# Last expert stage of a transformer-like tower: half of its tokens sorted by expert through DRAM, the other half left dense

## The chip, the cores and the metric

The kernel runs on one core of one Trainium2 chip. The metric is the device time of one execution in microseconds (us). Three timed executions are given for the kernel before; their median is the reference.

## What is computed

The reference is a tower of token embedding, four attention layers and four expert layers on 64 x 256 = 16384 tokens of width 64. The change touches the last expert layer alone. Its part of the reference, cut:

```python
def _L3_ffn_ref(x, gate_w, gate_b, w1, w2, w3):       # x: layer norm of h
    logits = jnp.einsum('bsd,de->bse', x, gate_w) + gate_b
    probs = jax.nn.softmax(logits, axis=-1)           # 16 experts
    top_probs, top_idx = jax.lax.top_k(probs, 2)
    top_probs = top_probs / jnp.sum(top_probs, axis=-1, keepdims=True)
    dispatch = jnp.sum(jax.nn.one_hot(top_idx, n_experts) * top_probs[..., None], axis=-2)
    h1 = jnp.einsum('bsd,edh->bseh', x, w1)           # 64 -> 128
    h2 = jnp.einsum('bsd,edh->bseh', x, w2)
    hidden = jax.nn.silu(h1) * h2
    expert_out = jnp.einsum('bseh,eho->bseo', hidden, w3)   # 128 -> 64
    return jnp.einsum('bseo,bse->bso', expert_out, dispatch)
h = h + _L3_ffn_ref(_layernorm(h), ...)
```

All experts are written out for all tokens, but only the two with the highest gate have a weight other than zero.

## The kernel before

A tensor of all tokens lies in SBUF as 128 partitions x 128 tiles x 64 (`g.H` the sum that runs through the tower, `g.X` a scratch tensor). `g.XT` is the normed input turned: 64 features in the lower and 64 in the upper half of the partitions, so that two tiles of tokens share a column range. Each stage is a `Stage` (line 58) with its own tiles and semaphores; it ends in a barrier of all engines, and every engine has its own program in it, in the order in which it is written. Engines wait for each other by semaphores alone.

The last layer consists of four stages, called in `forward` (line 3466):

- `turned_norm` (line 425, names `ln_f...`) normalizes `g.H` and turns the result into `g.XT`.
- `route` (line 690, names `routd_...`) has PE compute the 16 logits of each token, and DVE the softmax, the two best experts and their weights (`ratio_steps`, line 807: two turns of maximum, comparison, first index). `GateSplit` (line 767) splits the gates into three bf16 parts and has PE turn them into `g.GT`. Meanwhile SP loads the expert weights (`ExpertTables`, line 838, names `expd_in_...`).
- `experts` (line 885, names `expd_...`) is dense: 16 blocks of 1024 tokens, and for each block all 16 experts in turn, which makes 256 units. In a unit PE multiplies the tokens by W1 (`first`, tile `hp`), by W2 (`second`, tile `h2`), spreads the gate of this expert over 128 partitions (`gate`, tile `gp`) and multiplies the hidden values of the unit before by W3 into a sum over experts (`out`, tile `yp`). ACT computes the Silu of `hp`, DVE the two products (lines 1041 and 1046). After 16 experts ACT moves the block's sum (line 997), PE turns it (line 968), and DVE adds it to `g.H` (`add`, line 1028).
- `store` (line 1079) writes `g.H` to the output.

The order on PE is written by hand:

```python
for u in range(NU):
    gate(u)
    if gated and u:
        out(u - 1)
    if u + 1 < NU:
        first(u + 1)
        if gated:
            second(u + 1)
```

The second expert layer (`sequence_experts`, line 2135, names `expb_...`) is not changed, but it is used below for prices: it routes whole sequences, so that each tile of 256 tokens is computed with two experts only, whose weights POOL gathers from DRAM by an indirect DMA per tile (line 2190). There, 64 tiles follow each other with eight halves of matmuls each for the hidden values (line 2217) and for the output (line 2230) and a turn (line 2238). Other uses of indirect DMAs are a scatter of 128 DMAs in a row (line 2877) and gathers beside busy engines (line 3031).

Of the kernel before, what the change touches and what calls it, by code (L numbers as in the profile page):

```python
# [689 lines left out]
def route(nc, g, name, Wr, br, E, ahead, probs=False):  # L690

    with Stage(nc, name) as st:
# [9 lines left out]
        if probs:  # L702
            rsum, mx = st.sb("rsum", [P, TILES]), st.sb("mx", [P, TILES])
            shifted, exped = st.sem("shifted"), st.sem("exped")
        hot, tmp = g.X[:, :, 0:E], g.X[:, :, E:2 * E]
        gates = GateSplit(nc, g, st, E, tmp)
        with nc.Block() as block:
# [21 lines left out]
            def _(v):  # L729
# [8 lines left out]
                if probs:  # L738
                    link(nc.vector.tensor_reduce(mx[:], L, AX.X, ALU.max))
                    nc.vector.tensor_tensor(L, L, bc(mx[:], 2, E), ALU.subtract).then_inc(shifted, 1)  # L740
                    v.wait_ge(exped, 1)
                    link(nc.vector.reduce_sum(rsum[:], L, AX.X))
                    link(nc.vector.reciprocal(rsum[:], rsum[:]))
                    link(nc.vector.tensor_tensor(L, L, bc(rsum[:], 2, E), ALU.mult))
                    parts["pool"] = ratio_steps(nc, v, link, st, L, G, E, hot, tmp)
                else:
                    vec, parts["pool"], parts["act"] = top2_steps(nc, v, link, st, L, G, E, hot, tmp)
                    vec()
# [8 lines left out]
            @block.scalar  # L757
            def _(act):
                if probs:
                    act.wait_ge(shifted, 1)  # L760
                    nc.scalar.activation(L, L, ACT.Exp).then_inc(exped, 1)
                else:
                    parts["act"](act)
                gates.scalar(act)


class GateSplit:


    def __init__(self, nc, g, st, E, scratch):  # L770
        self.nc, self.g, self.E = nc, g, E
        self.g3 = g.GT[:, TOKENS // 2:].rearrange("p (t c) -> p t c", c=D)
        self.rest = scratch
# [17 lines left out]
    def tensor(self, pe):  # L791
        pe.wait_ge(self.split, 1)
        for c in range(TILES // 16):
# [7 lines left out]
    def scalar(self, act):  # L801
        for c in range(TILES // 16):
# [4 lines left out]
def ratio_steps(nc, v, link, st, L, G, E, hot, tmp):  # L807

    N = L.shape[1]
    rev = st.sb("rev", [P, E])  # L810
    best, r, total = (st.sb(x, [P, N]) for x in ("best", "r", "total"))
    made = st.sem("rev_made")
    v.wait_ge(made, 1)
    for turn in range(2):
        link(nc.vector.tensor_reduce(best[:], L, AX.X, ALU.max))
        link(nc.vector.tensor_tensor(hot, L, bc(best[:], 2, E), ALU.is_equal))
        link(nc.vector.tensor_tensor(tmp, hot, bc(rev[:], 1, N), ALU.mult))
        link(nc.vector.tensor_reduce(r[:], tmp, AX.X, ALU.max))
        link(nc.vector.tensor_tensor(hot, bc(rev[:], 1, N), bc(r[:], 2, E), ALU.is_equal))
        if turn == 0:  # L820
            link(nc.vector.tensor_tensor(G, hot, bc(best[:], 2, E), ALU.mult))
            link(nc.vector.tensor_copy(total[:], best[:]))
            link(nc.vector.scalar_tensor_tensor(L, hot, -4.0, L, ALU.mult, ALU.add))
        else:
            link(nc.vector.tensor_tensor(hot, hot, bc(best[:], 2, E), ALU.mult))
            link(nc.vector.tensor_tensor(G, G, hot, ALU.add))
# [58 lines left out]
def experts(nc, g, name, tables, target=None, hide=0, measure=False):  # L885
# [9 lines left out]
    with Stage(nc, name) as st:  # L895
# [15 lines left out]
        with nc.Block() as block:  # L911
# [101 lines left out]
            def _(v):  # L1013
# [22 lines left out]
                for u in range(NU):  # L1036
# [12 lines left out]
                    if e == 3 and i:  # L1049
                        add(i - 1)  # L1050
# [2481 lines left out]
```

## Time and profile before

| what | value |
|---|---|
| timed executions | 7834.65, 7845.01, 7849.28 us, median 7845.01 us |
| profiled execution | 7871.51 us, its span 7869.7 us |
| busy in the span | PE 71%, DVE 64%, ACT 33%, POOL 25% |
| mean granted TensorE clock | 0.837 |
| 7228 to 7432 us (inside the last expert stage) | PE busy 204.00 of 204 us, DVE 158.75, ACT 67.82, POOL 0 |

The profiled execution is 26.5 us above the median, outside the three timed ones. A row of the timeline gives the start of a piece of work in us from the start of the span, its length, the engine, the line of the kernel, the operation with out<-in, and in brackets the idle time before it and what ended it. A granted clock of 1.00 is the full 2.4 GHz, 0.50 is 1.2 GHz.

### The profile page before, as it was taken

How to read it: one execution, taken by the hardware profiler on the slowest of the kernel's cores; microseconds unless marked ns; L12 is line 12 of the kernel's file. 1: busy time of each engine (PE TensorE's matmuls, PEld its weight loads, DVE VectorE, ACT ScalarE, POOL GpSimd, SP SyncE). 2: the span in 40 equal slices, each digit the busy share in tenths (PEclk: the TensorE clock that was granted, in tenths of full speed). 3: DMA queues.
4: the chain of work that ended last, by engine and by line, in shares of the span. 5: the costliest groups of instructions: out<-in, count | busy, mean ns of one | idle time of the engine just before them, and what ended most of it. 6: DMA issues, size and time to landing. Idle time of an engine off the chain costs nothing. (4 is left out here: it accounts for less than half of the span.)

```text
span 7869.7 us, 109019 instructions
## 1 busy us (share of the span) xinstructions
PE 5574.5 (71%) x41259; PEld 3595.2 (46%) x41259; DVE 5064.5 (64%) x8887; ACT 2618.9 (33%) x4350; POOL 1990.9 (25%) x1992
## 2 busy tenths in 40 slices
PE   5769698563579998147676676676676078959998
PEld 3632366442346665135455555555554026833332
DVE  6879898875368887135465555564565266767776
ACT  3534333332246665012222222222222033223332
POOL 0010100035750000544434434444443601010000
PEclk7879899765689999578788788888787588969999
DMA  0200001132100000111111111111110100000000
GB/s 14 65 5 11 25 24 32 37 109 31 16 12 2 2 2 7 34 19 29 23 27 28 23 27 28 23 28 28 24 30 22 11 1 3 3 14 1 1 1 22
DMA packets 186693, 165.52 MB, mean 21 GB/s; under 512 B 87754, under 2 KB 167795, under 8 KB 184499
## 3 DMA queue, kind: packets, MB, share of 16 engines
q1 hardware_dynamic: 128814, 126.99, 5.6%
q0 software_dynamic: 57472, 32.64, 3.7%
q8 instruction: 275, 4.51, 0.2%
q14 instruction: 120, 0.98, 0.0%
q10 hardware_dynamic: 12, 0.39, 0.0%
HBM read 87.17 MB, written 50.67 MB: 18 GB/s over the span
## 5 line engine op out<-in xcount | busy, mean ns | idle before, releaser
L3043 PE MATMUL edges_bank<-part_room,hot_room 128*128 128x512 f32 x7168 | 1825.4, 418 | 1053.7 <-issue 536.0
L3043 PEld LDWEIGHTS edges_bank<-part_room,hot_room 128*128 128x128 f32 x7168 | 1446.9, 204 | 1432.2 <-issue 764.6
L3031 POOL DMA_INDIRECT XT<-gat_node_table,edges_idx x1152 | 1158.9, 1006 | 1485.6 <-DVE edges_inp_s L3198 1142.8
L3064 ACT COPY XT<-edges_bank 128x512 f32<-128x512 f32 x896 | 516.6, 600 | 2009.4 <-DMA gat_dst_table<-gat_a_dst 1048.0
L3134 DVE TENSOR_SCALAR hot_room<-edges_lanes,edges_nodes 128x512 fp32r<-128x512 f16 x896 | 384.3, 491 | 1178.9 <-DMA gat_dst_table<-gat_a_dst 1144.8
L3152 DVE COPY_PREDICATED XT<-edges_tabs_p,XT 128x1024 f32<-128x1024 int32 (+3 forms) x896 | 633.5, 707 | 41.0 <-DVE edges_acc_s L3200 7.3
L1005 ACT ACTIVATE expd_act_out<-expd_hp 128x1024 f32<-128x1024 f32 x256 | 261.9, 1023 | 526.0 <-PE expd_hp L927 526.0
L1041 DVE TENSOR_TENSOR expd_act_out<-expd_act_out,expd_h 128x1024 f32<-128x1024 f32 x256 | 312.6, 1221 | 185.9 <-ACT expd_act_out L1005 185.9
L1474 ACT ACTIVATE GT<-attc_sct 128x1024 f32<-128x1024 f32 x256 | 262.1, 1024 | 496.6 <-PE attc_sct L1394 309.3
L1460 ACT ACTIVATE GT<-attc_sc,attc_nm 128x256 f32<-128x256 f32 x1024 | 399.6, 480 | 82.3 <-DVE attc_nm L1526 69.2
L1525 DVE TENSOR_REDUCE attc_mx<-attc_sc 128x4 f32<-128x1024 f32 x256 | 313.2, 1224 | 160.3 <-PE attc_sc L1383 96.2
L1383 PE MATMUL attc_sc<-XT,attc_tT 64*128 64x256 f32 x2048 | 308.9, 422 | 127.3 <-ACT GT L1460 94.6
L1046 DVE TENSOR_TENSOR expd_hid<-expd_act_out,expd_gp 128x1024 f32<-128x1024 f32 x256 | 312.4, 1220 | 8.8
L1394 PE MATMUL attc_sct<-attc_tT,XT 64*128 64x256 f32 x2048 | 283.6, 396 | 41.6 <-issue 23.0
L1530 DVE TENSOR_REDUCE attc_rs<-GT 128x4 f32<-128x1024 f32 x256 | 310.2, 1212 | 1.4 <-ACT GT L1460 1.4
L505 POOL TENSOR_TENSOR ln_f_xn<-H,ln_f_mean 128x1024 f32<-128x1024 f32 x4 | 11.4, 2847 | 1170.4 <-DVE ln_f_shift L542 1170.4
L1404 PE MATMUL attc_op<-GT,attc_xB 128*64 128x256 f32 x2048 | 290.4, 402 | 15.4 <-ACT GT L1481 5.8
L1383 PEld LDWEIGHTS attc_sc<-XT,attc_tT 64*128 64x128 f32 x2048 | 191.6, 196 | 232.6 <-issue 177.9
L927 PE MATMUL expd_hp<-XT,expd_in_w 64*128 64x512 f32 x1024 | 290.6, 644 | 2.4 <-PEq L82 2.1
L959 PE MATMUL expd_yp<-expd_hid,expd_in_w 128*64 128x512 f32 x1024 | 276.2, 618 | 1.5 <-DVE expd_hid L1046 1.5
L927 PE MATMUL expd_h<-XT,expd_in_wg 64*128 64x512 f32 x1024 | 263.3, 591 | 0.0
L1394 PEld LDWEIGHTS attc_sct<-attc_tT,XT 64*128 64x128 f32 x2048 | 214.0, 198 | 66.6 <-issue 23.8
(767 smaller groups left out, 9335.7 us busy)
## 6 DMA issues: line engine op xcount, KB each, us to landing
edges_lanes<-gat_places SPq DMA_DIRECT2D x224, 128.0 KB
gat_states<-GT SPq DMA_DIRECT2D x32, 768.0 KB
XT<-gat_node_table,edges_idx POOLq DMA_INDIRECT x1152
expert_pairs<-in_L_ffn_W_dram SPq DMA_DIRECT2D x48, 256.0 KB
XT<-XT SPq DMA_DIRECT2D x32, 256.0 KB
XT<-XT SPq DMA_DIRECT2D x64, 128.0 KB
XT<-XT SPq DMA_DIRECT2D x128, 64.0 KB
gat_starts<-nodes_zeros SPq DMA_DIRECT2D x4, 1088.0 KB
```

Of the source, the lines that this page charges most:

```text
L927: m = nc.tensor.matmul(bank[:, odd, :], w[half, e, :], g.XT[half, i * U:(i + 1) * U], start=True, stop=True)
L1041: nc.vector.tensor_tensor(act_out[:, u % 2], act_out[:, u % 2], h2[:], ALU.mult).then_inc(product_ready, 1)
L1046: nc.vector.tensor_tensor(hid[:, u % 2], act_out[:, u % 2], gp[:], ALU.mult).then_inc(hid_full, 1)
L1383: m = nc.tensor.matmul(sc[(0, 1, 1, 0)[hp]][:, n, a * S:(a + 1) * S], tT[half, b % NB, hp, a * P:(a + 1) * P], x(b, half), start=True, sto ...
L1394: m = nc.tensor.matmul(sct[:, n, j * S:(j + 1) * S], x(b, half)[:, j * P:(j + 1) * P], tT[half, b % NB, hp, :], start=True, stop=True)
L1460: m = nc.scalar.activation(prob[:, hp % 2, n, a, :], sc[(0, 1, 1, 0)[hp]][:, n, a * S:(a + 1) * S], ACT.Exp, bias=nm[:, b % 2, n, hp, a:a ...
L1525: link(vec.tensor_reduce(best, sc[(0, 1, 1, 0)[hp]][:].rearrange("p n (a s) -> p n a s", s=S), AX.X, ALU.max))
L3031: nc.gpsimd.indirect_dma_start(out=rows[:, k, c, :], out_offset=None, in_=q.t_table, in_offset=bass.IndirectOffsetOnAxis(ap=idx[:, k, c:c ...
L3043: m = nc.tensor.matmul(banks[t % BANKS][:], hot[:, (k * GROUPS + j) % 2, b, t, :], parts[:, p, b].rearrange("p u c -> p (u c)"), start=b = ...
L3064: nc.scalar.copy(fetched[:, (k * GROUPS + j) % 2, t].rearrange("p u c -> p (u c)"), banks[t % BANKS][:]).then_inc(fetched_in, 1)
L3134: m = vec.tensor_scalar(hot[:, (k * GROUPS + j) % 2, b], lanes[:, j], nodes[:, b:b + 1], None, ALU.is_equal)
L3152: vec.copy_predicated(half(0, w), taken(s, w), half(w, 2 * w)).then_inc(halved, 1)
```

## The change

Half of the tokens of the last layer, the tiles 64 to 127, are no longer computed with all 16 experts. The routing stage also counts, for these 8192 tokens with two experts each, how many choose each expert, and gives each of the 16384 pairs a slot: the slots of one expert lie together and are rounded up to tiles of 256. At most 79 such tiles are needed, and 79 are always computed. SP also fills the slots in DRAM with zeros, and builds a table in DRAM with the three weights of an expert side by side.

Then three stages follow where one was. The first is the dense stage over the first 4 blocks (64 units); meanwhile POOL scatters the rows of the second half of the tokens to their slots, with 128 indirect DMAs. The second, `sorted_experts` (names `exps_...`), runs over the 79 tiles: SP loads 256 rows, POOL gathers the weights of the tile's expert, PE turns the rows, DVE moves them, PE multiplies by W1 and W2, ACT computes the Silu, DVE the product, PE multiplies by W3, ACT moves the result, SP stores it. The third is the dense stage again over the next 4 blocks (names `expe_...`); meanwhile POOL fetches the results back with 128 indirect DMAs, and every 8 units DVE weighs those of 8 tiles of tokens and adds them to `g.H` (`collect.add`). The norm before now keeps its result in `g.X`.

```diff
-    turned_norm(nc, g, "ln_f3", g.H, known=True)
+    turned_norm(nc, g, "ln_f3", g.H, keep=g.X, known=True)
     with Stage(nc, "expd_in") as kept:
         tables_d = ExpertTables(nc, kept, I["L3_ffn_w1"], I["L3_ffn_w3"], Wg=I["L3_ffn_w2"])
-        route(nc, g, "routd", I["L3_ffn_gate_w"], I["L3_ffn_gate_b"], 16, probs=True, ahead=tables_d)
-        experts(nc, g, "expd", tables_d, target=g.H)
+        sort = ExpertSort(nc, g, kept, I["L3_ffn_w1"], I["L3_ffn_w2"], I["L3_ffn_w3"])
+        route_sorted(nc, g, "routd", I["L3_ffn_gate_w"], I["L3_ffn_gate_b"], sort, ahead=tables_d)
+        experts(nc, g, "expd", tables_d, target=g.H, blocks=4, spread=sort)
+        sorted_experts(nc, g, "exps", sort)
+        experts(nc, g, "expe", tables_d, target=g.H, first_block=4, blocks=4, collect=sort)
+SORTED, SLOTS_TILE, COLLECT = TILES // 2, 2 * P, 8
+class ExpertSort:
...
+        self.COUNT = 2 * SORTED * P // SLOTS_TILE + E - 1
...
+    def sync(self, sp):
...
+        sp.dma_start(self.rows_in.rearrange("(p n) d -> p n d", p=P), bc(self.zeros, 1, n)).then_inc(self.cleared, 16)
+        for half in (slice(0, D), slice(D, P)):
+            sp.dma_start(rows[:, half, 0:P], W1).then_inc(self.built, 16)
+            sp.dma_start(rows[:, half, P:2 * P], W2).then_inc(self.built, 16)
+        sp.dma_start(rows[:, :, 2 * P:], W3).then_inc(self.built, 16)
...
+    def scatter(self, pool):
+        pool.wait_ge(self.cleared, 16)
+        for t in range(SORTED):
+            for c in range(2):
+                self.nc.gpsimd.indirect_dma_start(
+                    out=self.rows_in, out_offset=bass.IndirectOffsetOnAxis(ap=self.slot[:, t, c:c + 1], axis=0),
+                    in_=self.g.X[:, TILES - SORTED + t, :], in_offset=None).then_inc(self.scattered, 16)
...
+    def add(self, v, link, k, target):
...
+        v.wait_ge(self.fetched[k], 256)
+        link(vec.tensor_tensor(y, y, bc(self.gate[:, t, :], 3, D), ALU.mult))
+        link(vec.tensor_tensor(y[:, :, 0, :], y[:, :, 0, :], y[:, :, 1, :], ALU.add))
+        link(vec.tensor_tensor(x, x, y[:, :, 0, :], ALU.add))
+def route_sorted(nc, g, name, Wr, br, sort, ahead):
...
+                v.wait_ge(ranked, 1)
+                link(vec.tensor_copy(tot, pl[:, 1].rearrange("p t e -> p e t")))
...
+                link(vec.tensor_tensor_scan(flat[0], flat[1], flat[2], 0.0, ALU.mult, ALU.add))
...
+def sorted_experts(nc, g, name, sort):
+    COUNT = sort.COUNT
+    NX, NW, NY, NH = 6, 6, 4, 3
+    LAG = NX + 4
...
+                sp.wait_ge(sort.scattered, 16 * 2 * SORTED)
+                for i in range(COUNT + LAG):
+                    if i < COUNT:
+                        if i >= NX:
+                            sp.wait_ge(x_turned, i - NX + 1)
+                        sp.dma_start(xs[:, i % NX], rows_in[i]).then_inc(loaded[i % NX], 16)
+                    k = i - LAG
+                    if k >= 0:
+                        sp.wait_ge(y_moved, k + 1)
+                        sp.dma_start(rows_out[k], ys[:, k % NY]).then_inc(stored[k % NY], 16)
...
+                for j in range(COUNT):
+                    if j >= NW:
+                        pool.wait_ge(used, j - NW + 1)
+                    nc.gpsimd.indirect_dma_start(
+                        out=chosen[:, j % NW, :], out_offset=None, in_=sort.weights,
+                        in_offset=bass.IndirectOffsetOnAxis(ap=sort.weight_row[:, j:j + 1], axis=0)).then_inc(gathered[j % NW], 16)
...
+                turn(0)
+                for i in range(COUNT + 2):
+                    if i + 1 < COUNT:
+                        turn(i + 1)
+                    if i < COUNT:
+                        hidden(i)
+                    if i >= 2:
+                        out(i - 2)
...
-def experts(nc, g, name, tables, target=None, hide=0, measure=False):
+def experts(nc, g, name, tables, target=None, hide=0, measure=False, first_block=0, blocks=None, spread=None, collect=None):
...
+            @block.gpsimd
+            def _(pool):
+                if spread is not None:
+                    spread.scatter(pool)
+                if collect is not None:
+                    collect.fetch(pool)
...
                     if e == 3 and i:
                         add(i - 1)
+                    if collect is not None and u and u % COLLECT == 0:
+                        collect.add(v, link, u // COLLECT - 1, target)
...
                 add(NB - 1)
+                if collect is not None:
+                    for k in range((NU - 1) // COLLECT, SORTED // 8):
+                        collect.add(v, link, k, target)
```

On PE, in the last layer, one unit followed the other, 256 of them; so it stood in the kernel before (`expd_hp0` and `expd_h2` are the banks of the first two products, `expd_gp` the gates, `expd_yp` the sum):

```order
L927 MATMUL expd_hp0<-XT,expd_in_w 128x512 x2
L927 MATMUL expd_h2<-XT,expd_in_wg 128x512 x2
L945 MATMUL expd_gp<-GT,expd_in_pick 128x512 x2
L959 MATMUL expd_yp<-expd_hid,expd_in_w2 64x512 x2
L927 MATMUL expd_hp0<-XT,expd_in_w 128x512 x2
```

Between the two dense stages of 64 units each, PE now has 79 tiles in the stage with names `exps_`, of which the first stand so (`exps_pt` is the turned input, `exps_hp` the two hidden products side by side, `exps_yp` the result):

```order
L1103 MATMUL exps_pt1<-ident,XT 128x128
L1112 MATMUL exps_hp0<-exps_xT,exps_chosen 128x128 x4
L1121 MATMUL exps_yp0<-exps_chosen,exps_hid 128x64 x2
L1103 MATMUL exps_pt0<-ident,XT 128x128
L1112 MATMUL exps_hp1<-exps_xT,exps_chosen 128x128 x4
L1121 MATMUL exps_yp1<-exps_chosen,exps_hid 128x64 x2
```

A tile has a turn, four products of 128 columns and two of 64, and no matmul for the gates; 128 of the 256 units of eight products are gone.

On POOL the stages of the last layer were nearly empty before; these rows are those from the norm to the end:

```order
L505 TENSOR_TENSOR ln_f_xn<-H,ln_f_mean 128x1024
L507 TENSOR_TENSOR ln_f_xn<-ln_f_xn,ln_f_rstd 128x1024
L479 UNCONDITIONAL_BRANCH
L81 ISA
L751 UNCONDITIONAL_BRANCH
L832 IOTA routd_rev 128x16
L779 MEMSET GT 128x4096
L872 MEMSET expd_in_pick 128x1024
L879 AFFINE_SELECT expd_in_pick<-expd_in_pick 128x2048 x6
```

Now the scatter stands in the first dense stage, the gathers of weights in the sorted one, and the fetch in the second dense one (L81 is the barrier between stages):

```order
L878 DMA sorted_in<-X,expd_in_slot 20224x64 x128
L1198 UNCONDITIONAL_BRANCH
L81 ISA
L1087 UNCONDITIONAL_BRANCH
L1093 DMA exps_chosen<-expert_rows,expd_in_weight_row 128x320 x79
L1071 UNCONDITIONAL_BRANCH
L81 ISA
L1204 UNCONDITIONAL_BRANCH
L886 DMA X<-sorted_out,expd_in_slot 128x64 x128
```

The engine whose queue was empty in these stages now holds 335 indirect DMAs, and each of the three stages ends only when its share of them is issued.

On DVE, in the second dense stage, three more instructions stand behind the second product of every eighth unit; these are the rows around the first place:

```order
L1335 TENSOR_TENSOR expe_act_out<-expe_act_out,expe_h 128x1024
L1340 TENSOR_TENSOR expe_hid<-expe_act_out,expe_gp 128x1024
L895 TENSOR_TENSOR X<-X,expd_in_gate 128x1024
L896 TENSOR_TENSOR X<-X 128x8x64
L897 TENSOR_TENSOR H<-H,X 128x512
L1335 TENSOR_TENSOR expe_act_out<-expe_act_out,expe_h 128x1024
```

Before, the first product of the next unit (L1041) followed the second product directly, with nothing in between but one addition to H per block.

## Rows read from the trace of the kernel before

**Rows 1.** Windows: us, busy PE, PEld, DVE, ACT, POOL, clock, DMA share, GB/s.
```profile
6925.00:7024.00 99.00, 34.31 (x320) 32.87 (x320) 56.96 (x32) 10.35 (x10) 16.06 (x8) 0.52 0.17 27
...
7228.00:7432.00 204.00, 204.00 (x916) 64.63 (x914) 158.75 (x133) 67.82 (x68) 0.00 (x0) 1.00 0.00 1
```

**Rows 2.** Timeline, one unit of the last expert stage.
```profile
7121.97 1.13 PE L927 MATMUL expd_hp<-XT,expd_in_w 64*128 64x512 f32 x4
7122.31 1.22 DVE L1046 TENSOR_TENSOR expd_hid<-expd_act_out,expd_gp 128x1024 f32<-128x1024 f32 x1
...
7122.93 1.02 PE L927 MATMUL expd_h<-XT,expd_in_wg 64*128 64x512 f32 x4
...
7124.10 1.08 PE L959 MATMUL expd_yp<-expd_hid,expd_in_w 128*64 128x512 f32 x4
7124.20 1.22 DVE L1041 TENSOR_TENSOR expd_act_out<-expd_act_out,expd_h 128x1024 f32<-128x1024 f32 x1 [0.67 <-ACT expd_act_out L1005]
```

**Rows 3.** Line 1046: count, ns min/median/max, first and last start.
```profile
L1046 DVE TENSOR_TENSOR expd_hid<-expd_act_out,expd_gp x256: 1220/1220/1223, 7030.7 to 7842.2; 128x1024 f32<-128x1024 f32 x128
```

**Rows 4.** Timeline, first and last work of the dense stage, and the store.
```profile
7024.84 2.08 PE L927 MATMUL expd_hp<-XT,expd_in_w 64*128 64x512 f32 x4 [2.07 <-PEq L82]
...
7845.95 0.69 DVE L1028 TENSOR_TENSOR H<-H,expd_yt 128x512 f32<-128x512 f32 x1 [2.51 <-PE expd_yt L968]
7847.78 14.24 SPq L1089 DMA_DIRECT2D out_dram<-H  x4
```

**Rows 5.** Timeline, the routing stage from the first maximum on.
```profile
6969.92 2.29 DVE L815 TENSOR_REDUCE routd_best<-routd_L 128x128 f32<-128x2048 f32 x1
...
7013.54 1.23 DVE L789 CAST GT<-X 128x2048 bf16<-128x2048 f32 x1
...
7020.17 3.76 ACT L804 COPY GT<-routd_gt 128x1024 bf16<-128x1024 bf16 x4 [0.21 <-PE routd_gt L798]
```

**Rows 6.** Groups by line and form: a scan on DVE (busy us, mean ns).
```profile
L3200 DVE TENSOR_TENSOR_SCAN edges_acc_s<-edges_decay,edges_inp_s 128x1300 f32<-128x1300 f32 x32 | 91.7, 2867 | 1.1
```

**Rows 7.** Timeline, a tile of the second expert layer at full clock.
```profile
1715.76 0.71 PE L2217 MATMUL expb_hp<-XT,expb_chosen 64*128 64x128 f32 x8
...
1716.40 0.66 PE L2230 MATMUL expb_yp<-expb_hid,expb_chosen 128*64 128x128 f32 x8
1716.52 0.84 ACT L2262 ACTIVATE expb_hid<-expb_hp,expb_sel 128x256 f32<-128x256 f32 x2 [0.40 <-PE expb_hp L2217]
...
1716.99 0.33 PE L2238 MATMUL expb_yt<-ident,expb_yT 128*128 128x128 f32 x1
...
1717.25 0.72 PE L2217 MATMUL expb_hp<-XT,expb_chosen 64*128 64x128 f32 x8
```

**Rows 8.** Timeline, the same layer at its start, two tiles at half clock.
```profile
1578.09 1.23 PE L2217 MATMUL expb_hp<-XT,expb_chosen 64*128 64x128 f32 x8
...
1580.70 1.23 PE L2217 MATMUL expb_hp<-XT,expb_chosen 64*128 64x128 f32 x8
```

**Rows 9.** Windows of the second expert layer.
```profile
1566.00:1580.00 14.00, 10.11 (x69) 7.78 (x69) 7.87 (x17) 5.90 (x13) 8.05 (x8) 0.50 0.39 105
...
1640.00:1680.00 40.00, 28.88 (x195) 20.34 (x193) 21.45 (x37) 13.69 (x35) 10.39 (x11) 0.54 0.45 139
...
1690.00:1700.00 10.00, 9.89 (x113) 7.11 (x111) 10.00 (x26) 6.27 (x18) 6.99 (x6) 1.00 0.44 119
```

**Rows 10.** Timeline, matmuls of another stage with 128x128 weights and 64 columns.
```profile
6880.41 0.66 PE L1955 MATMUL attd_r<-attd_wp,attd_oT 128*128 128x64 f32 x4
```

**Rows 11.** Line 2877, a scatter of 128 indirect DMAs on POOL, nothing beside it.
```profile
L2877 POOL DMA_INDIRECT gat_starts<-gat_a_dst,gat_start_row x128: 963/969/1022, 3206.5 to 3370.9; - x128
```

**Rows 12.** Timeline of POOL, a gather in a stretch with DVE 100% busy.
```profile
1695.08 1.29 POOL L2190 DMA_INDIRECT expb_chosen<-expert_pairs,expb_idx  x1 [0.30 <-issue]
```

**Rows 13.** Timeline, the SP queue under a loaded stretch.
```profile
1639.67 12.86 SPq L2501 DMA_DIRECT2D XT<-XT  x21
```

More of the change, by code:

```diff
@@ L792, in tensor @@
         pe.wait_ge(self.split, 1)
-        for c in range(TILES // 16):
+        for c in range(self.tiles // 16):
             if c >= 2:
@@ L801, in scalar @@
     def scalar(self, act):
-        for c in range(TILES // 16):
+        for c in range(self.tiles // 16):
             act.wait_ge(self.turned, c + 1)
             self.nc.scalar.copy(self.g.GT[:, c * 8 * P:(c + 1) * 8 * P], self.pt[c % 2][:]).then_inc(self.moved, 1)
[L807 to L826, printed above, removed]
-            link(nc.vector.tensor_tensor(total[:], total[:], best[:], ALU.add))
-    link(nc.vector.reciprocal(total[:], total[:]))
-    link(nc.vector.tensor_tensor(G, G, bc(total[:], 2, E), ALU.mult))
-    def pool_part(pool):
-        nc.gpsimd.iota(rev[:], pattern=[[-1, E]], base=E, channel_multiplier=0,
-                       allow_small_or_imprecise_dtypes=True).then_inc(made, 1)
-    return pool_part
 class ExpertTables:
@@ L882, in gpsimd, with __init__, clear, fetch @@
                 pool.wait_ge(self.picked, done)
-def experts(nc, g, name, tables, target=None, hide=0, measure=False):
+class ExpertSort:
+    def __init__(self, nc, g, st, W1, W2, W3):
+        self.nc, self.g = nc, g
+        self.sources = W1, W2, W3
+        self.E = E = W1.shape[0]
+        self.COUNT = 2 * SORTED * P // SLOTS_TILE + E - 1
+        self.slot = st.sb("slot", [P, SORTED, 2], I32)
+        self.gate = st.sb("gate", [P, SORTED, 2])
+        self.weight_row = st.sb("weight_row", [P, self.COUNT], I32)
+        self.zeros = g.stats[:].rearrange("p t s -> p (t s)")[:, 0:D]
+        self.rows_in = nc.dram_tensor("sorted_in", [self.COUNT * SLOTS_TILE, D], F32).ap()
+        self.rows_out = nc.dram_tensor("sorted_out", [self.COUNT * SLOTS_TILE, D], F32).ap()
+        self.weights = nc.dram_tensor("expert_rows", [E * P, 5 * D], F32).ap()
+        self.built, self.blank, self.cleared, self.scattered, self.own = (
+            st.sem(n) for n in ("rows_built", "blank", "rows_cleared", "scattered", "sort_own"))
+        self.fetched = [st.sem(f"fetched{k}") for k in range(SORTED // 8)]
+    def sync(self, sp):
+        W1, W2, W3 = self.sources
+        rows = self.weights.rearrange("(e p) f -> e p f", e=self.E)
+        sp.wait_ge(self.blank, 1)
+        n = self.COUNT * SLOTS_TILE // P
+        sp.dma_start(self.rows_in.rearrange("(p n) d -> p n d", p=P), bc(self.zeros, 1, n)).then_inc(self.cleared, 16)
[3 more added lines that the diff above has]
+        sp.dma_start(rows[:, :, 2 * P:], W3).then_inc(self.built, 16)
+    def clear(self):
+        self.nc.gpsimd.memset(self.zeros, 0.0).then_inc(self.blank, 1)
+    def scatter(self, pool):
[5 more added lines that the diff above has]
+                    in_=self.g.X[:, TILES - SORTED + t, :], in_offset=None).then_inc(self.scattered, 16)
+    def fetch(self, pool):
+        back = self.g.X[:].rearrange("p (t c) d -> p t c d", c=2)
+        for t in range(SORTED):
+            for c in range(2):
+                self.nc.gpsimd.indirect_dma_start(
+                    out=back[:, t, c, :], out_offset=None, in_=self.rows_out,
+                    in_offset=bass.IndirectOffsetOnAxis(ap=self.slot[:, t, c:c + 1], axis=0)).then_inc(self.fetched[t // 8], 16)
+    def add(self, v, link, k, target):
+        vec, t = self.nc.vector, slice(8 * k, 8 * k + 8)
+        y = self.g.X[:].rearrange("p (t c) d -> p t c d", c=2)[:, t]
+        x = target[:, TILES - SORTED + 8 * k:TILES - SORTED + 8 * k + 8, :]
+        v.wait_ge(self.fetched[k], 256)
+        link(vec.tensor_tensor(y, y, bc(self.gate[:, t, :], 3, D), ALU.mult))
+        link(vec.tensor_tensor(y[:, :, 0, :], y[:, :, 0, :], y[:, :, 1, :], ALU.add))
+        link(vec.tensor_tensor(x, x, y[:, :, 0, :], ALU.add))
```

258 lines of the change are left out of this document (230 added, 28 removed).

## The prediction

> **What bounds the kernel now.** First I read the windows of the last layer. A row gives the length of the window, the busy time of each engine with its instructions, the granted clock (1.00 is 2.4 GHz, 0.50 is 1.2 GHz), the DMA share and the rate. In a window of 204 us inside the dense stage PE is busy in all 204 at clock 1.00, DVE in 159, ACT in 68, POOL and DMA in none [rows 1]. So PE sets the time there, and POOL and the DMA queues are free. In the routing stage PE is busy in only 34 of 99 us and the granted clock is 0.52 [rows 1]. Then I read one unit in the timeline: the next W1 product starts after the W3 product, and the two products on DVE take 1.22 us each, after which DVE is idle for 0.67 us [rows 2]. The second DVE product starts 256 times, first at 7030.7 and last at 7842.2 us [rows 3]: 811.5 / 255 = 3.182 us per unit, with the block ends in it. The whole dense stage lasts from 7024.84 to 7846.64 us [rows 4], 821.8 us, so 821.8 - 256 x 3.182 = 7.2 us are its filling and draining. The change attacks this stage, 10% of the kernel.
>
> **What it removes.** Of 256 units 128 remain, in two stages of 64: 128 x 3.182 = 407.3 us gone.
>
> **What it adds.** (1) The second dense stage has its own 7.2 us. Two more changes of stage cost 1.1 us each (7846.64 to 7847.78 [rows 4]), 2.3 us.
>
> (2) The sorted stage: 79 tiles. Its tile on PE is nearly that of the second expert layer: the four hidden products have the same form there, which lists them as eight instructions, 0.64 us from their start to the next work at full clock; the turn 0.26; and a whole tile 1.49 us (1715.76 to 1717.25 [rows 7]). The two W3 products have 128x128 weights and 64 columns, as in another stage, where four instructions take 0.66 us, some 0.6 to the next work [rows 10]. Sum 0.64 + 0.6 + 0.26 = 1.5 us. Other engines per tile: ACT's Silu over 256 columns is half of the 0.84 us in [rows 7], and a move of 128 less than that; DVE has 384 columns; both under 1 us. SP issues a load and a store per tile, at 12.86 / 21 = 0.61 us each [rows 13]: 1.22 us. POOL issues a gather per tile, 1.29 to 1.59 us ([rows 11, 12], below). The transfers are 164 KB of weights and twice 66 KB of tokens; where DMA moved 119 GB/s its share was 0.44 [rows 9], so some 270 GB/s when full (an estimate), 295 KB in 1.1 us. All are near or below 1.5, and none is far below. The other end is the same layer at half clock: 1578.09 to 1580.70, 2.61 us per tile [rows 8]. Between 1.5 and 2.6 I take 1.7, by the row at full clock: where PE works without gaps the clock was 1.00 (last window of [rows 9]), and the 0.2 are for waits, since a tile here waits for three transfers instead of one. 79 x 1.7 = 134.3 us. Its start: of the first 14 us of the second expert layer PE was busy in 10.1, all at clock 0.50 [rows 9]. That makes 4 us of waiting for the first gather, and four tiles at 2.6 us, 4 us more than at full clock. For the end I take 6, near the dense stage's 7.2, as a last store has to land. In all 148.3 us.
>
> (3) Adding the results: 8 times three DVE instructions, of 1024, 512 and 512 columns: 1.22 + 0.68 + 0.68 = 2.6 us [rows 2, 4]. Behind them stands the next unit's first product, for which PE's W2 product of the unit after waits. DVE's idle 0.67 us per unit and a little slack of PE absorb about 1.1 of it, so 1.5 us reach PE, and PE, with no gap of its own, never gains them back: 7 x 1.5 + 2.6 for the last, which has nothing beside it, is 13 us. Bounds: 3, if slack takes all but the last, and 21, if none.
>
> (4) Routing. From the first maximum to the last cast it took 44.9 us (6969.92 to 7014.77), then 9.2 us of turns and copies until 7023.93 [rows 5]. With half of the gates dense, many operations of 2048 columns (2.29 us [rows 5]) become one or two of 1024 (1.22 [rows 2]); counted through the new order I get 38.8 us. Behind the last cast DVE now has a tail: a scan of 1024 (2.2 ns per column [rows 6], 2.3 us), four operations of 1024 (5.0), two of 2048 (4.6), two of 1264 (3.0), a memset and a dozen small ones (3.1): 18 us, beside which the turns are hidden. 38.8 + 18 - 44.9 - 9.2 = +3 us. The norm's new place costs nothing: its tiles only no longer wait for buffers.
>
> (5) What I cost at nothing. SP's clearing of 5.2 MB and building of 2.6 MB: the whole output, 4.2 MB, is issued in 14.24 us [rows 4], so some 30 us in a stage of 99 [rows 1]; the loads of the dense stage stand ahead of them. The scatter: 128 indirect DMAs at (3370.9 - 3206.5) / 127 = 1.29 us [rows 11], 166 us, hidden behind a dense stage of 64 x 3.182 + 7.2 = 210.8 us. Beside a DVE busy all the time one took 1.29 + 0.30 = 1.59 us [rows 12]; then 204 us, still covered. The cover ends at 210.8 / 128 = 1.65 us. The fetch must bring 16 per 8 units: 20.7 us, at worst 25.4, against 25.5 us. If either lasts longer, it is exposed.
>
> At this point a rule of the Trainium skill speaks against the change. "SBUF — State Buffer", section "SBUF: two separate sides", says that a DMA issued by GpSimd stalls while VectorE holds the port pair that both share, with an example of 620 ns alone and 3100 ns beside a copy. By 3.1 us per DMA the scatter and the fetch would each outlast their stage by 186 us, and the sum would be 7983 us. The trace shows a hold of some 0.3 us, not of 2.5 [rows 11, 12].
>
> **The sum.** -407.3 + 7.2 + 2.3 + 148.3 + 13 + 3 = -233.5 us. The profiled execution took 7871.5 us, 26.5 above the median of the three timed ones; 7638 against it, and 7845 - 234 = **7611 us** against the median.
>
> **Rivals.**
>
> A slow tile. PE waits in each tile for a load, a gather or a store, and stays at half clock: the middle of the second expert layer had PE busy in 28.9 of 40 us at clock 0.54 [rows 9]. For it: SP, POOL and DMA are all within 30% of PE's 1.5 us. Against it: there the waits came from another chain, as gathers at full clock kept up [rows 7]. 79 x 2.6 instead of 1.7 adds 71 us: 7682. Chance 0.22.
>
> POOL outlasts its cover a little. At 2.0 us per indirect DMA, 45 us of the scatter and as many of the fetch are exposed: 7701. For it: 1.59 is near 1.65. Against it: 1.59 needed a DVE busy all the time on two operands in SBUF, while a unit leaves it idle for 0.67 us and reads one operand from PSUM. Chance 0.05.
>
> The other side: POOL gets through only while DVE is idle, which in the dense stage is once per unit [rows 2]. Then an indirect DMA takes 3.18 us, the scatter 407 and the fetch as much, 196 us each beyond the cover, and the kernel is slower: 7611 + 393 = 8004. It decides from 2 x (128 x t - 210.8) = 234 on, t = 2.56 us. The rule of the Trainium skill told above ("SBUF — State Buffer", "SBUF: two separate sides") would make this case likely. Against it stands the 1.29 us in [rows 12], beside a DVE without any idle time. Chance 0.04.
>
> That the change doesn't do what it says I can exclude: the order shows 64 + 79 + 64 units, and the 79 don't depend on the routing.
>
> **Numbers.** My forecast has 0.68, the rivals 0.22, 0.05 and 0.04; 0.01 is left for no change. A measurement of this kernel can tell about 0.2%, 16 us. My case alone: 79 x 1.5 us and adding for 3 us give 7585, and the median's own spread of 10 makes it 7575; upward a tile of 2.0 us gives 7635. The range goes up to the slow tile's 7682 and 8 more: 7575 to 7690. Faster 0.95, same 0.01, slower 0.04.
>
> **What would show it.** Right: the two dense stages at 3.18 us per unit, 211 and some 224 us; the sorted stage near 148 us, PE busy in most of it at a clock near 1.00; POOL's scatter done some 40 us before the first dense stage ends; DVE never waiting for a fetch. Wrong: a clock near 0.5 in the sorted stage, with PE waiting for DMA, or SP's or POOL's queue without a gap in it; a dense stage that ends with POOL alone at work; a routing stage longer by more than 10 us, if SP's queue holds up its end.

## The result and the profile after

The changed kernel takes 7963.27 us (median of 8 runs, 7960.12 to 7973.99), the kernel before 7842.35 us (8 runs, 7834.33 to 7859.7): ratio 1.0155, 95% interval 1.0144 to 1.0166. It is 121 us slower where 234 less were forecast. The profiled execution took 7939.66 us (span 7938.0). From the start of the routing stage to the last addition are 1041 us (6873.6 to 7914.6), before 922 (6924.5 to 7846.6): the loss, 119 us, lies in the last layer.

Windows of the last layer after the change: length, busy time of PE, PEld (its weight loads), DVE, ACT and POOL with the number of instructions, granted clock, DMA share, GB/s. They are to be read against [rows 1].

```profile
7000.00:7140.00 140.00, 27.18 (x58) 5.62 (x56) 9.77 (x8) 4.10 (x4) 104.07 (x110) 0.50 0.07 25
7160.00:7340.00 180.00, 177.76 (x784) 55.62 (x785) 137.04 (x114) 57.65 (x58) 0.00 (x0) 0.99 0.00 1
7360.00:7520.00 160.00, 160.00 (x862) 130.44 (x863) 47.37 (x133) 43.28 (x133) 62.38 (x66) 0.50 0.43 123
7560.00:7690.00 130.00, 22.50 (x48) 4.74 (x46) 7.33 (x6) 4.10 (x4) 98.33 (x105) 0.50 0.14 27
```

The first and the fourth window lie in the two dense stages while POOL issues its indirect DMAs: in the first, DVE runs 8 instructions, which are four units, in 140 us; 140 us of the old stage held 44 units. The second window is the first dense stage after POOL's last DMA, at the old pace. The third is the sorted stage: PE is never idle, and at half clock.

By source line: POOL's two loops, and the second DVE product of the first dense stage (count, ns min/median/max, first and last start). The last is to be read against [rows 3].

```profile
L878 POOL DMA_INDIRECT sorted_in<-X,expd_in_slot x128: 954/959/1062, 6979.2 to 7142.4; - x128
...
L886 POOL DMA_INDIRECT X<-sorted_out,expd_in_slot x128: 940/945/948, 7539.9 to 7698.5; - x128
...
L1340 DVE TENSOR_TENSOR expd_hid<-expd_act_out,expd_gp x64: 1220/1220/1223, 6984.6 to 7336.8; 128x1024 f32<-128x1024 f32 x64
```

POOL itself is never held: a DMA takes 0.96 us in the scatter, 0.95 in the fetch. But the 64 products that needed 63 x 3.182 = 200 us now spread over 352.

The timeline of one unit in that stretch, with POOL's other rows and the weight loads left out:

```profile
7038.00 1.02 ACT L1299 ACTIVATE expd_act_out<-expd_hp 128x1024 f32<-128x1024 f32 x1 [33.26 <-remote]
...
7038.68 0.96 POOL L878 DMA_INDIRECT sorted_in<-X,expd_in_slot  x1 [0.30 <-issue]
...
7039.08 2.08 PE L1221 MATMUL expd_hp<-XT,expd_in_w 64*128 64x512 f32 x4 [19.63 <-issue]
...
7049.27 1.22 DVE L1335 TENSOR_TENSOR expd_act_out<-expd_act_out,expd_h 128x1024 f32<-128x1024 f32 x1 [32.39 <-remote]
...
7050.55 2.08 PE L1221 MATMUL expd_h<-XT,expd_in_wg 64*128 64x512 f32 x4 [9.39 <-issue]
...
7054.87 1.22 DVE L1340 TENSOR_TENSOR expd_hid<-expd_act_out,expd_gp 128x1024 f32<-128x1024 f32 x1 [4.38 <-remote]
...
7056.15 0.61 PE L1239 MATMUL expd_gp<-GT,expd_in_pick 64*128 64x512 bf16 x2 [3.52 <-issue]
...
7056.69 1.98 PE L1253 MATMUL expd_yp<-expd_hid,expd_in_w 128*64 128x512 f32 x4
...
7077.20 1.02 ACT L1299 ACTIVATE expd_act_out<-expd_hp 128x1024 f32<-128x1024 f32 x1 [38.18 <-remote]
```

Read who answers whom, and how fast. ACT ends at 7039.02 and PE starts at 7039.08; DVE ends at 7050.49 and PE starts at 7050.55: toward PE 0.06 us. But the W1 product started at 7039.08 for 2.08 us, and the ACT that needs it starts at 7077.20, 36 us after its end. What waits for a matmul waits long; what PE waits for comes at once. "remote" in a kernel on one core means that the profile found no instruction that ends near the release. PE's ends are modelled, so whether the product itself is late or only the signal that it is done is not to be seen. The distances tell more. From DVE at 7049.27 to DVE at 7054.87 are 5.6 us, and between the products that the two wait for lie two matmul instructions (the gate's). On to ACT at 7077.20 are 22.3 us and eight matmuls (W3's and the next W1's). From ACT at 7038.00 to DVE at 7049.27 are 11.3 us and four. Each time it is 2.8 us per matmul, and 14 of them make the unit's 39.2 us: as if one matmul were let through every 2.8 us.

The timeline of a tile of the sorted stage:

```profile
7431.16 1.23 PE L1112 MATMUL exps_hp<-exps_xT,exps_chosen 64*128 64x128 f32 x8
...
7432.31 1.11 PE L1121 MATMUL exps_yp<-exps_chosen,exps_hid 128*128 128x64 f32 x4
...
7433.22 0.42 PE L1103 MATMUL exps_pt<-ident,XT 128*128 128x128 f32 x1
...
7433.57 1.23 PE L1112 MATMUL exps_hp<-exps_xT,exps_chosen 64*128 64x128 f32 x8
```

A tile takes 2.41 us, with one PE instruction directly behind the other and no wait between them. That is near the 2.61 us at half clock of [rows 8], not the 1.49 at full clock of [rows 7].

### The profile page after: what moved, and what is told of

The parts are those of the page before. It is cut to its first block and busy times, and to the rows that moved or that the text cites. A ratio compares the mean times of both kernels' runs of the same rounds, so it can differ in the third digit from the quotient of the medians.

```text
span 7938.0 us, 108022 instructions
## 1 busy us (share of the span) xinstructions
PE 5356.0 (67%) x40434; PEld 3600.8 (45%) x40434; DVE 4835.1 (61%) x8833; ACT 2530.9 (32%) x4368; POOL 2315.2 (29%) x2332
## 3 DMA queue, kind: packets, MB, share of 16 engines
q14 instruction: 124, 1.02, 0.0%
## 5 line engine op out<-in xcount | busy, mean ns | idle before, releaser
L2065 ACT ACTIVATE X<-attb_r 128x2048 f32<-128x2048 f32 x64 | 120.2, 1878 | 268.8 <-PE attb_r L2022 268.8
L2361 DVE TENSOR_TENSOR X<-attd_r,attd_decay 128x2048 f32<-128x2048 f32 x64 | 146.6, 2291 | 81.9 <-PE attd_r L2264 81.9
L1703 PEld LDWEIGHTS attc_op<-GT,attc_xB 128*64 128x64 f32 x2048 | 132.1, 139 | 136.1 <-issue 103.0
L1335 DVE TENSOR_TENSOR expd_act_out<-expd_act_out,expd_h 128x1024 f32<-128x1024 f32 x64 | 78.2, 1221 | 182.7 <-remote 136.7
L1335 DVE TENSOR_TENSOR expe_act_out<-expe_act_out,expe_h 128x1024 f32<-128x1024 f32 x64 | 78.1, 1221 | 177.5 <-remote 120.6
```

Source lines behind the costliest of these rows:

```text
L1703: m = nc.tensor.matmul(op[half, 0:S], xB[:, b % NB, j, (2 * hp + n) * D:(2 * hp + n + 1) * D], probT[:, hp % 2, n, j, :], start=hp + j == ...
```

## The experiments

For the dense stages the theory "rate" says: indirect DMAs that POOL issues one every 1.26 us, more than about a dozen in a row, hold back what waits for TensorE. Its rivals are the traffic of small rows ("traffic"), POOL and VectorE keeping each other from SBUF ("shared port"), and the way POOL issues any DMA. For the sorted stage there are two theories: the tiles' own narrow products lose the clock ("thin stream"), or the clock was lost at the change of stage and does not come back ("lost at the stage change").

**paced.** POOL waits for the stage's units between its DMAs, in scatter and fetch alike:

```diff
+ def pace(n):
+     u, second = divmod(n - 8, 2)
+     if u >= 0:
+         pool.wait_ge(hid_full if second else act_done, u + 1)
  for t in range(SORTED):
      for c in range(2):
+         pace(2 * t + c)
          self.nc.gpsimd.indirect_dma_start(
```

> The change, but POOL may issue only two of its 128 scatters (first dense stage) and of its 128 fetches (second) for each unit of the stage, the one after the SiLU of a unit, the other after its gated product; the first eight go ahead. Same DMAs, same bytes, same stages. Theory 'rate': POOL's indirect DMAs one every 1.26 us, a dozen and more in a row, are what holds the matmuls' results back; at two per 3.18 us (1.6 us each, the pace of expb, where nothing was held) the dense stages go back to 211 and 224 us, the whole to 7963 - 151 - 151 = about 7660 us. Theory 'traffic': the 128 x 128 rows of 256 bytes cost about 1.2 us of stage per DMA however they are spaced: no gain, 7960. Theory 'shared port' (POOL and VectorE keep each other from SBUF): VectorE is as busy as before in each unit, so little gain, 7900 or more, and POOL's DMAs would grow beyond 0.96 us.

Measured: 7670.46 us, ratio 0.9793 (0.9773 to 0.9812) to the kernel before (7838.52 beside it). By source line:

```profile
L879 POOL DMA_INDIRECT sorted_in<-X,expd_in_slot x128: 952/957/1065, 7012.4 to 7214.8; - x128
...
L1347 DVE TENSOR_TENSOR expd_hid<-expd_act_out,expd_gp x64: 1220/1220/1222, 7017.7 to 7225.9; 128x1024 f32<-128x1024 f32 x64
```

The same DMAs are issued over 202 us instead of 163, and the products take 208 us instead of 352. So it is not the traffic, since the bytes are the same, and not the port, since VectorE was busy in 149 of 204 us (7012 to 7216), POOL's DMAs kept their 0.96 us, and the loss was gone. The rate is left, or the fact that POOL now waits for the units of its stage.

**extra_indirect, extra_half_rows, extra_spaced_short, extra_spaced_long, extra_plain_pool, extra_plain_sp.** The kernel before with 128 DMAs that nobody needs beside its dense stage:

```diff
+ for k in range(128):
+     nc.gpsimd.indirect_dma_start(
+         out=spare, out_offset=bass.IndirectOffsetOnAxis(ap=row[:, k:k + 1], axis=0),
+         in_=g.X[:, k % TILES, :], in_offset=None).then_inc(copied, 16)
...
+     nc.gpsimd.memset(idle[:], 0.0).then_inc(numbered, 1)
+     pool.wait_ge(numbered, k + 2)
...
+     nc.gpsimd.dma_start(spare[k * P:(k + 1) * P, :], g.X[:, k % TILES, :]).then_inc(copied, 16)
```

Five of the six are timed once, extra_indirect twice. The first piece is extra_indirect; extra_half_rows takes `row[0:D]` and `g.X[0:D]` in it. The second stands behind each DMA in the two spaced runs, with `idle` of 128 x 32 (short) or 128 x 256 (long). The third replaces the first in extra_plain_pool, and on SP's queue in extra_plain_sp.

> The kernel before, and POOL issues 128 indirect scatters (128 rows of 256 bytes each) one after the other beside its one dense stage of 407 us, into a DRAM array that nothing reads. Theories 'rate' and 'traffic': the stage is some 150 us longer, as each of the two dense stages of the change was, so about 7842 + 150 = 7990 us, and TensorE's results come late only while POOL issues. If the stall of the change came of something else in it (the half stages, the sorted layout of the slots, the collect adds), nothing happens: 7842 to 7850.

> The kernel before with the 128 extra indirect scatters beside its dense stage, each with 64 rows instead of 128. Theory 'rows' (what fills up is filled by the row, 101 of them each us): half as many rows, and if POOL then issues a DMA in 0.8 us, the stall lasts as long as POOL issues, some 85 to 95 us of it lost: about 7925 us; none at all if POOL's DMA takes as long as with 128 rows, since 51 rows per us are fewer than at the paced 80. Theory 'DMAs' (each indirect DMA costs its 1.18 us whatever its rows): 7990.

> The kernel before with the 128 extra indirect scatters of 128 rows, and between two of them POOL sets a tile of 128 x 32 to zero and waits for that alone: a spacing of about 1.45 us by estimate (1.26 + 0.13 and the wait), without a wait for another engine. Theory 'rate': the loss is below 151 us; whether it is gone at this spacing is open (0 to 120 us): 7840 to 7960. If the paced kernel lost nothing because POOL waited for the stage's own units, and not because of its pace: 150 us, 7990.

> The same with a tile of 128 x 256: a spacing of about 1.65 us, above the 1.6 of the paced kernel. Theory 'rate': nothing is lost, 7835 to 7850 us. If it was the waiting for the stage's units that helped: 150 us, 7990.

> The kernel before, and POOL issues 128 plain DMAs (not indirect; the same 128 rows of 256 bytes to DRAM) one after the other beside its one dense stage. If it is POOL's way of issuing that delays the matmuls (POOL writes every row's descriptors itself), the stage is longer again, by 100 us or more where the DMAs follow each other as closely as 1.26 us. If it is the indirect form (addresses taken from a table), nothing happens: 7830 to 7850.

> The kernel before, and SP's queue issues the same 128 plain DMAs one after the other beside the dense stage; POOL does nothing. Theory 'rate of POOL': no other engine is held, 7830 to 7850 us. Theory 'traffic' (16384 rows of 256 bytes to DRAM, now as fast as SP can issue them): the stage is longer, by about 150 us if each DMA costs what POOL's cost.

Measured. Spacing is the time from the first to the last of the 128 DMAs, over 127; the stretch is that from the first to the last of the 256 second DVE products, 811.5 us in [rows 3].

| run | spacing, us | stretch, us | lost, us | whole, us | before beside it |
|---|---|---|---|---|---|
| extra_half_rows | 1.20 | 966.7 | 155.2 | 8028.57 | 7878.61 |
| extra_indirect | 1.29 | 963.4 | 151.9 | 7989.49, ratio 1.0201 (1.0171 to 1.0232) | 7838.52 |
| extra_spaced_short | 1.42 | 933.8 | 122.3 | 8012.49 | 7878.61 |
| extra_spaced_long | 1.59 | 811.5 | 0.0 | 7886.99 | 7878.61 |
| extra_plain_pool | 0.55 | 811.5 | 0.0 | 7828.60 | 7839.27 |
| extra_plain_sp | 0.50 | 811.5 | 0.0 | 7840.06 | 7839.27 |

The whole of a single run is less sure than the stretch, which is read within one trace.

By source line, extra_indirect, extra_spaced_long and extra_plain_pool, in this order:

```profile
L927 POOL DMA_INDIRECT spare<-X,expd_row x128: 955/962/1043, 7002.1 to 7165.5; - x128
...
L1061 DVE TENSOR_TENSOR expd_hid<-expd_act_out,expd_gp x256: 1220/1221/1223, 7007.1 to 7970.5; 128x1024 f32<-128x1024 f32 x128
```

```profile
L928 POOL DMA_INDIRECT spare<-X,expd_row x128: 957/964/1045, 7040.8 to 7242.2; - x128
...
L1064 DVE TENSOR_TENSOR expd_hid<-expd_act_out,expd_gp x256: 1220/1220/1223, 7046.1 to 7857.6; 128x1024 f32<-128x1024 f32 x128
```

```profile
L925 POOL DMA_DIRECT2D spare<-X x128: 537/540/644, 6982.2 to 7052.5; - x128
...
L1057 DVE TENSOR_TENSOR expd_hid<-expd_act_out,expd_gp x256: 1220/1221/1223, 6987.7 to 7799.2; 128x1024 f32<-128x1024 f32 x128
```

So the loss needs nothing else of the change. It needs the indirect form: the same bytes by plain DMAs, from POOL or SP and more than twice as dense, cost nothing. It goes by the DMA, not by the row: with half the rows it is no smaller, so the theory "rows" falls. And it ends between spacings of 1.42 and 1.59 us, where POOL waits for no other engine: what helped in paced was the pace, not the waiting for units. At 1.42 us the loss, 122 us, is at the upper end of what had been left open; in the middle of POOL's loop a unit takes 14 to 25 us there, from one ACT start to the next, not 39.2.

**burst8, burst32.** As paced, but POOL issues 8 or 32 DMAs in a row between two waits:

```diff
- u, second = divmod(n - 8, 2)
- if u >= 0:
-     pool.wait_ge(hid_full if second else act_done, u + 1)
+ if n and n % BURST == 0:
+     pool.wait_ge(hid_full, n // 2)
```

> As the paced kernel, but in bursts: eight indirect DMAs one after the other at 1.26 us, and the next eight four units (12.7 us) later, in both dense stages. Theory 'backlog' (something fills while POOL issues at 1.26 us, the matmuls' results come late from about the 12th in a row, and it empties in a pause): nothing is lost, as paced, 7660 to 7675 us. Theory 'every back-to-back DMA costs 1.2 us': as the change itself, 7940 to 7960.

> The same with bursts of 32 (40 us of issue) every 16 units (51 us), four in each stage. Theory 'backlog': the first dozen of a burst cost nothing, the last twenty some 1.1 us each, and up to 10 us more go by until it is empty: 22 to 33 us a burst, eight bursts, 7670 + 180 to 260 = 7850 to 7930 us. If only the mean rate over the stage counts (1.6 us per DMA, as paced): 7670.

Measured: 7692.76 and 7892.56 us, one run each. The first dense stage's 64 products spread over 224.8 and 314.1 us (paced 208.2, unhindered 200). Bursts of 32 lose what "backlog" expected: 222 us more than paced, 28 a burst. Bursts of 8 were expected to be free, and in the first stage they were not: it lost 17 us against paced, 1 us a burst. In the second stage, whose products spread over 221.5 us where paced had 221.2, they lost nothing more than paced. So a dozen in a row is no safe number.

**extra_split.** extra_indirect with each of the gate products cut into two of half the columns:

```diff
- m = nc.tensor.matmul(gp[:, odd, :], pick[half, e, :], g.GT[half, i * U:(i + 1) * U], start=True, stop=True)
+ for n in (0, U // 2):
+     m = nc.tensor.matmul(gp[:, odd, n:n + U // 2], pick[half, e, :],
+                          g.GT[half, i * U + n:i * U + n + U // 2], start=True, stop=True)
```

> As extra_indirect, but the gate products of the dense stage, two matmuls of 512 columns in each unit, are four of 256: 16 matmuls a unit instead of 14, the same columns. While POOL issues, a unit took 39.2 us both with a DMA every 1.27 us and with one every 1.20 us, 2.8 us for each of its 14 matmuls. Theory 'one matmul at a time' (each matmul, whatever its columns, is let through once in 2.8 us): 16 x 2.8 = 44.8 us a unit. Theory 'columns' (TensorE's operands or results come slowly): 39.2 us a unit again. The time of the whole tells nothing here: POOL issues as long as before, so about 150 us are lost again.

Measured: 8001.98 us in one run (7851.02 beside it). ACT's timeline while POOL issues:

```profile
7053.05 1.02 ACT L1022 ACTIVATE expd_act_out<-expd_hp 128x1024 f32<-128x1024 f32 x1 [33.98 <-DMA edges_att<-in_L_ffn_att_src_dram]
7097.85 1.02 ACT L1022 ACTIVATE expd_act_out<-expd_hp 128x1024 f32<-128x1024 f32 x1 [43.78 <-DMA edges_att<-in_L_ffn_att_src_dram]
7142.65 1.02 ACT L1022 ACTIVATE expd_act_out<-expd_hp 128x1024 f32<-128x1024 f32 x1 [43.78 <-DMA edges_att<-in_L_ffn_att_src_dram]
```

A unit takes 44.80 us, twice: 16 x 2.80. So the hold goes by the matmul, not by its columns. (The releaser in the brackets is guessed, and not the right one: that DMA belongs to another stage.)

**wide_w3, bridge.** Both on paced, the first edit for wide_w3 (ScalarE then copies columns 64 to 127 of each half), the second for bridge:

```diff
- m = nc.tensor.matmul(yp[j % 2][:, a * D:(a + 1) * D], hid[:, j % NH, a, :], chosen[:, j % NW, 2 * P:],
+ m = nc.tensor.matmul(yp[j % 2][:, a * P:(a + 1) * P], hid[:, j % NH, a, :], chosen[:, j % NW, 2 * P - D:],
...
+ for _ in range(24):
+     nc.tensor.matmul(yp[1][:], g.ident[:], g.H[:, 0:8, :].rearrange("p t d -> p (t d)"), start=True, stop=True)
  turn(0)
```

> The paced kernel, and in the sorted stage W3's product streams 128 columns instead of 64 (the last 64 of W2, whose products are thrown away, and the 64 of W3); ScalarE copies the last 64 out. Theory 'thin stream': the tiles run at half clock because TensorE streams few columns for its weight loads; with 20 % more columns the granted clock of the sorted stage rises above 0.50 and the tile falls from 2.41 us towards 1.5: the stage from 197 to 130-150 us. Theory 'lost at the stage change': the clock stays at 0.50 and the four wider matmuls cost up to 0.2 us a tile: 2.41 to 2.6 us, the stage 197 to 213.

> The paced kernel, and at the start of the sorted stage, where TensorE waits for the first rows and weights for some 5 us, it does 24 useless products of 512 columns. Theory 'lost at the stage change': the clock was lost in that gap (0.77, then 0.50), and tiles that begin at 1.00 keep it: 79 tiles of about 1.5 us, the stage 130 to 150 us. Theory 'thin stream': the clock falls to 0.50 again a few tiles on, and the stage is 197 us plus the part of the useless products that doesn't fit into the wait, up to 210.

Measured: 7615.24 and 7659.0 us, one run each. A tile in wide_w3's timeline:

```profile
7290.45 0.71 PE L1114 MATMUL exps_hp<-exps_xT,exps_chosen 64*128 64x128 f32 x8
...
7291.10 0.71 PE L1123 MATMUL exps_yp<-exps_chosen,exps_hid 128*128 128x128 f32 x4
...
7291.64 0.27 PE L1105 MATMUL exps_pt<-ident,XT 128*128 128x128 f32 x1
...
7291.85 0.71 PE L1114 MATMUL exps_hp<-exps_xT,exps_chosen 64*128 64x128 f32 x8
```

A tile takes 1.40 us where it took 2.41. The window of its tiles:

```profile
7240.00:7350.00 110.00, 100.70 (x926) 78.98 (x927) 43.96 (x141) 40.48 (x141) 67.23 (x71) 1.00 0.68 188
```

Windows of bridge: the useless products, the tiles after them, the later tiles.

```profile
7213.00:7235.00 22.00, 22.00 (x48) 9.48 (x48) 0.00 (x0) 0.00 (x0) 5.74 (x6) 0.93 0.22 63
7236.00:7284.00 48.00, 42.82 (x408) 34.47 (x406) 19.98 (x64) 17.85 (x62) 27.40 (x29) 1.00 0.65 180
7285.00:7400.00 115.00, 113.55 (x610) 92.86 (x609) 32.89 (x92) 31.03 (x96) 40.82 (x44) 0.50 0.40 116
```

The bridge carried the full clock into the stage. Some thirty tiles ran at it, from 7238.34 to 7282.28 at 1.52 us each on the mean, 1.35 where nothing waited; then the tiles with W3 products of 64 columns lost it, though PE had been busy in 43 of the 48 us ahead. That is later than the "few tiles" that had been expected. With 128 columns in these products the clock rose by itself and stayed, with PE idle in 9.3 of 110 us: so idle time is not what took it in bridge. "Lost at the stage change" falls. "Thin stream" is left, and shown of it is this much: these tiles lose the full clock with 64 columns in the W3 products and keep it with 128.

**paced_wide, paced_wide_even.** wide_w3 once more, then with two DMAs ahead instead of eight:

```diff
- SORTED, SLOTS_TILE, COLLECT, AHEAD = TILES // 2, 2 * P, 8, 8
+ SORTED, SLOTS_TILE, COLLECT, AHEAD = TILES // 2, 2 * P, 8, 2
```

> The paced kernel with W3's product over 128 columns, once more, timed against the kernel before. Dense stages 211 and 224 us, the sorted stage 131 us: 7615 to 7630 us, 0.971 to 0.974 of the kernel before.

> paced_wide with two DMAs ahead instead of eight, so that POOL issues two per unit from the start. In paced and paced_wide the units 3 to 5 of each dense stage took 4.4 to 9.9 us instead of 3.14, some 8 us a stage, after the first ten DMAs had followed each other at 1.26 us. Theory 'rate': those are gone, the dense stages take 211 and 226 us, the whole 0.9706 x 7840 - 16 = about 7594 us, 0.968 of the kernel before. If the start of a stage is slow for another reason: 0.9706 again.

Measured for paced_wide: 7647.91 us, above the 7615 to 7630 expected; but the kernel before took longer there too, and the ratio, 0.9706 (0.9693 to 0.9719) of 7878.61, is at the lower end of 0.971 to 0.974. For paced_wide_even: 7590.59 us (7578.22 to 7593.03), 0.9681 (0.9668 to 0.9695) of 7841.17: 251 us faster than the kernel before, the best of all. Its first dense stage and its sorted stage by source line:

```profile
L1347 DVE TENSOR_TENSOR expd_hid<-expd_act_out,expd_gp x64: 1220/1220/1222, 7001.2 to 7202.9; 128x1024 f32<-128x1024 f32 x64
...
L1114 PE MATMUL exps_hp<-exps_xT,exps_chosen x632: 272/272/579, 7212.0 to 7336.8; 64*128 64x128 f32 x158
```

The 64 units take 201.7 us, where paced took 208.2: even ten DMAs in a row had cost 6.5 us.

## Why the prediction was wrong

The step that failed is (5), "What I cost at nothing": the scatter "hidden behind a dense stage". It asked whether POOL's 166 us are shorter than their cover, and they were (POOL was done 198 us before the stage's end), but it took for granted that the cover keeps its own length beside them. The first dense stage took 362.4 us (6978.79 to 7341.18) instead of 210.8, the second 375.2 (7539.4 to 7914.63) instead of 223.8: +151.6 and +151.4. extra_indirect shows the same 151.9 with nothing else changed, paced takes it away.

The second miss is a term of the sum, in (2): 1.7 us per tile were put down, and 2.41 were measured, to the end of the stage. From the end of the one dense stage to the start of the other are 198.2 us, two stage changes of 1.1 us in it: 196 instead of 148.3, +47.7. The sum of prices, 1.5 us at full clock, was sound: in bridge, while the clock was 1.00, the same tiles took 1.52. What failed is the clock. The reason given for it, that where PE works without gaps the clock was 1.00, is refuted by the third window above: PE is busy in 160.00 of 160 us, at clock 0.50. It was read from a layer whose output products have 128 columns [rows 7], where those of the sorted stage have 64. The rival "slow tile" had the size (2.6) and the clock, with a mechanism that did not happen: PE waited for nothing. Of the signs of being wrong, the clock near 0.5 came without the waiting for DMA that was to go with it. wide_w3 shows that the width of the W3 products decides here: 64 columns more in each, all useless, take the tile to 1.40 us where nothing waits. In paced_wide_even it is 1.6 us on the mean, with the waits and the start at half clock in it (124.8 us from the first to the last of the 79 tiles' hidden products).

The smaller terms held. The length of a dense stage of 64 units with its filling was put at 210.8 us: paced_wide_even's first dense stage lasts 212 (6995.3 to 7207.3). Routing, after the change, from the first maximum to the last cast:

```profile
6919.05 2.29 DVE L979 TENSOR_REDUCE routd_best<-routd_L 128x128 f32<-128x2048 f32 x1
...
6977.29 0.26 DVE L1025 TENSOR_SCALAR expd_in_weight_row<-routd_expert,lane 128x79 int32<-128x79 f32 x1
```

That is 58.5 us against 54.0 in [rows 5], +4.5 where +3 was forecast. For the adding, the unit with an addition is the long one in ACT's timeline of paced_wide_even, where nothing else hindered the stage:

```profile
7454.68 1.02 ACT L1306 ACTIVATE expe_act_out<-expe_hp 128x1024 f32<-128x1024 f32 x1 [0.47 <-issue]
7457.82 1.02 ACT L1306 ACTIVATE expe_act_out<-expe_hp 128x1024 f32<-128x1024 f32 x1 [2.12 <-PE expe_hp L1228]
7462.73 1.02 ACT L1306 ACTIVATE expe_act_out<-expe_hp 128x1024 f32<-128x1024 f32 x1 [3.88 <-PE expe_hp L1228]
```

It takes 4.91 us instead of 3.14, so the eight additions cost 7 x 1.77 + 2.6 = 15 us against 13; this difference is part of the second dense stage's. Together 151.6 + 151.4 + 47.7 + 1.5 = 352 us, the whole distance from 7611 to 7963.

The rival on the other side came near the time, 8004, by a mechanism that is not there: no DMA of POOL took 3.18 us. Nor does the rule of the Trainium skill ("SBUF — State Buffer", section "SBUF: two separate sides"), whose 7983 was nearer still, describe it: by it POOL waits for VectorE, and here the others waited, while POOL's DMAs kept their 0.96 us, in paced (see its row of L879) even beside a VectorE busy in 149 of 204 us. That section has VectorE take the port pair with an instruction in a two-port mode or with two inputs in SBUF; both products of this stage read one operand from PSUM, so 7983 rests on a hold whose second condition is not met here and whose first no run here shows. A time that agrees does not confirm a mechanism; the row of the engine said to wait does.

Could it have been read before? The trace of before has a stretch of the same look. Its windows row from 1880 to 2080, in the attention stage attc, and two of its waits (engine, line, who released it: us in total, times, longest):

```profile
1880.00:2080.00 200.00, 103.27 (x525) 61.06 (x525) 77.48 (x100) 49.20 (x110) 157.47 (x187) 0.67 0.16 12
```

```profile
DVE attc_tT L1516 <- remote: 33.6, 4, 13.5
...
DVE attc_mx L1525 <- remote: 28.5, 6, 11.0
```

POOL issues indirect DMAs 1.25 us apart there, in groups with a few of its own instructions between them; PE is busy half of the time, and VectorE waits up to 13.5 us for something that the profile calls remote. The prediction took POOL's price from a place where nothing ran beside it [rows 11], and from one where a gather took 1.59 us with its pause [rows 12], a spacing at which extra_spaced_long lost nothing. That this older stretch has the same cause was not tried.

Open is why an indirect DMA does this and a plain one does not, and whether a held matmul computes late or only reports late; that needs more than these traces hold. Open is also whether the waits of the sorted stage at full clock are in part the same hold: in the window of wide_w3 POOL issues 71 gathers in 110 us, one every 1.55, between the 1.42 that lost time and the 1.59 that did not.

## What to carry to other kernels

Work on an idle engine is free only if the work that is to hide it keeps its pace beside it: look in the trace for a stretch in which both already run together at that rate, and compare the engines there with the same work alone. Space POOL's indirect DMAs by waits on the work that covers them (two per unit of 3.1 us here) instead of issuing them at once; the pacing turned +121 us into -168. Where PE is busy without a gap and the windows still show clock 0.50, try wider products: 64 useless columns in each W3 product took the 79 tiles, from the first to the last of their hidden products, from 187 us to 125.

## What the hardware showed that was not expected

- While POOL issued indirect DMAs 1.20 to 1.29 us apart, one matmul took effect every 2.80 us, at 512 columns as at 256, f32 or bf16; ACT's and DVE's instructions kept their durations (1.02 and 1.22 us), and what they released on PE started 0.06 us later. At 1.59 us apart nothing of it was left. Plain DMAs of the same bytes, 0.50 and 0.55 us apart, did nothing of the kind.
- A PE busy in 160 of 160 us was granted half clock throughout; with 64 columns more in two of its products per tile it was granted the full clock, though idle in 9.3 of 110 us.
